# Order of the prologue's products, split of the first chunks' low parts and steps of the gate choice in a four-stage gated block

**Trace summary.** The page is one execution under the profiler, slowest core; times in us unless marked ns, Lnnn a source line. Parts: engine busy times, 40 slices in busy tenths (PEclk is TensorE's granted clock), DMA queues, the critical chain, the costliest instruction groups (busy, mean ns, idle before and its releaser), DMA issues. The chain is left out here.

```text
span 302.9 us, 6566 instructions; the slowest of 8 cores (299.0 to 302.9 us)
## 1 busy us (share of the span) xinstructions
PE 273.2 (90%) x2669; PEld 223.3 (74%) x2669; DVE 190.5 (63%) x371; ACT 185.2 (61%) x316; POOL 166.0 (55%) x177
## 2 busy tenths in 40 slices
PE   1998786999999999999999999599999689999993
PEld 1677575878888888888888748486747367888882
DVE  3736879897568947373746465966735871774443
ACT  3573866869656686776758665576233464974550
POOL 3183496668998979788795529883106000470000
PEclk9999998999999999999999999979979958999999
DMA  7999856876776395859676624630000000000001
GB/s 198 239 270 326 303 178 174 253 243 190 257 218 216 89 310 164 253 132 225 215 209 216 204 77 134 181 107 2 0 0 2 2 2 0 3 1 2 0 2 36
DMA packets 24971, 42.66 MB, mean 141 GB/s; under 512 B 1842, under 2 KB 17260, under 8 KB 24940
## 3 DMA queue, kind: packets, MB, share of 16 engines
q1 hardware_dynamic: 24780, 42.10, 46.3%
q10 hardware_dynamic: 160, 0.14, 0.1%
HBM read 41.97 MB, written 0.26 MB: 139 GB/s over the span
## 5 line engine op out<-in xcount | busy, mean ns | idle before, releaser
L222 POOL TENSOR_TENSOR g_ws_split<-g_ws_raw,g_ws_split 128x512 bf16<-128x512 f32 x104 | 128.9, 1273 | 87.0 <-ACT g_ws_split L215 63.9
L878 PE MATMUL banks<-g_sh_zt,g_ws_split 128*128 128x256 bf16 x960 | 114.3, 274 | 7.2 <-DVE g_e_hg L938 5.0
L878 PEld LDWEIGHTS banks<-g_sh_zt,g_ws_split 128*128 128x128 bf16 x960 | 93.6, 98 | 20.7 <-DVE g_e_hg L938 6.7
L215 ACT ACTIVATE g_ws_split<-g_ws_raw 128x1024 bf16<-128x1024 f32 x72 | 72.0, 1055 | 3.5 <-DMA g_ws_raw<-in_L_xattn_Wkv 3.3
L897 PE MATMUL banks<-g_ws_split,g_e_hg 128*128 128x256 bf16 x576 | 70.6, 273 | 0.6 <-DVE g_e_hg L938 0.6
L897 PEld LDWEIGHTS banks<-g_ws_split,g_e_hg 128*128 128x128 bf16 x576 | 56.5, 98 | 7.9 <-issue 0.9
L938 DVE TENSOR_TENSOR g_e_hg<-banks,g_e_hg 128x512 bf16<-128x512 f32 x48 | 33.0, 688 | 31.9 <-ACT g_e_hg L922 31.7
L932 DVE SCALAR_TENSOR_TENSOR banks<-banks,g_eb_col,g_e_acted 128x256 f32<-128x256 f32 x64 | 28.1, 485 | 26.2 <-PE banks L878 26.2
L922 ACT ACTIVATE g_e_hg<-banks 128x512 bf16<-128x512 f32 x48 | 28.6, 596 | 21.7 <-DVE banks L932 21.2
L916 ACT ACTIVATE g_e_acted<-banks,g_eb_col 128x256 f32<-128x256 f32 x64 | 26.8, 470 | 18.9 <-PE banks L878 18.9
L222 DVE TENSOR_TENSOR g_ws_split<-g_ws_raw,g_ws_split 128x2048 bf16<-128x2048 f32 x10 | 24.4, 2440 | 0.1
(11 more groups left out here) (268 smaller groups left out, 304.2 us busy)
## 6 DMA issues: line engine op xcount, KB each, us to landing
g_ws_raw<-in_L_ffn_W SPq DMA_DIRECT2D x22, 1024.0 KB, 6.4
g_ws_raw<-in_L_ffn_w SPq DMA_DIRECT2D x16, 512.0 KB, 4.5
g_ws_raw<-in_L_xattn_Wkv SPq DMA_DIRECT2D x4, 1024.0 KB, 9.0
g_ws_split<-in_L_ffn_W SPq DMA_DIRECT2D x2, 1024.0 KB, 22.7
g_ws_raw<-in_L_xattn_Wq SPq DMA_DIRECT2D x1, 1024.0 KB, 6.4
g_ws_raw<-in_L_xattn_Wout SPq DMA_DIRECT2D x1, 1024.0 KB, 5.2
dp_ctx<-in_ctx SPq DMA_DIRECT2D x1, 512.0 KB, 4.8
g_sh_x<-in_x SPq DMA_DIRECT2D x1, 256.0 KB, 3.4
```

The lines of the kernel that those rows point to most:

```text
L215: act.activation(self.split[:, i % self.SPLIT, 0, cols], self.source(i)[:, cols], ACT.Copy).then_inc(self.s_high, 1)
L222: last = eng.tensor_tensor(self.split[:, i % self.SPLIT, 1, cols], self.source(i)[:, cols], self.split[:, i % self.SPLIT, 0, cols], ALU.su ...
L878: mm = pe.matmul(self.S.ps[:, bank, i * T:(i + 1) * T], self.in_weights(which, wp)[:, k, m * P:m * P + P], self.S.zt[:, ap, k, :], start=( ...
```

**Old kernel.**

| what | value |
|---|---|
| time, median of 3 runs | 304.23 us (304.23 to 304.4) |
| profiled execution: its time, its span on the slowest core | 304.59 us, 302.9 us |
| TensorE busy (share of the span) | 273.2 us (90%) |
| VectorE, ScalarE, GpSimd busy | 190.5, 185.2, 166.0 us |
| TensorE busy from 16 to 24, 24 to 32, 32 to 40 us (of 8 each) | 8.00, 7.14, 5.79 us |
| TensorE busy from 40 to 50 and 50 to 60 us (of 10 each) | 7.42, 9.32 us |
| TensorE busy from 90 to 150 us (of 60) | 59.01 us |

**Computes.**

```python
x = x + tanh(g_xattn[0]) * depool(layernorm(x), ctx, lens, W_in, ...)  # decay-weighted pick of ctx + norm(x) @ W_in
x = x + tanh(g_ffn[0])   * moe0(layernorm(x))       # 8 experts, top 2, silu gate: (silu(xW1+b1) * (xW0+b0)) W2 + b2
x = x + tanh(g_xattn[1]) * cross(layernorm(x), ctx) # 16 heads, keys and values from ctx (512 wide) through Wkv
x = x + tanh(g_ffn[1])   * latent_moe(layernorm(x)) # attention, then 8 experts, top 2, gelu
```

**Patch.** The input products come ahead of all key products; the row spread moves to an earlier place and to bank 7. Constant products (`keep_clock`) are put between the first small products. The keys go in six calls of one pass each, the last of them behind the first pair of the expert loop. The low part of chunk 0 goes from GpSimd to VectorE; of chunks 2 and 3 GpSimd makes the first half and VectorE the second; that of chunk 4 goes from GpSimd to VectorE. The key copies start one step later, and the gate choice is cut into `choose` and `settle`, over steps 1 to 4 in place of 0 and 1.

```diff
+    def shared(self, i):
+        return i in (self.FFN0, self.FFN0 + 1)
     def on_vector(self, i):
-        if i < self.FFN0 + 3:
-            return i in (self.FFN0, self.FFN0 + 1)
+        if i < self.FFN0:
+            return i == self.KEYS
...
+    def first_half_low(self, pool, i):
+        pool.wait_ge(self.s_high, 2 * i + 1)
+        self.low_part(pool, i, 0, self.WIDTH // 2, self.WIDTH // self.PIECES).then_inc(self.s_lowp, 1)
+    def second_half_low(self, dve, i):
+        dve.wait_ge(self.s_high, 2 * i + 2)
+        self.low_part(dve, i, self.WIDTH // 2, self.WIDTH, self.WIDTH // 2).then_inc(self.s_lowv, 1)
...
+    def settle(self, dve, turn):
+        link, row, top = self.S.link, self.row, self.top
+        kept = (self.best, self.second)[turn]
+        dve.wait_ge(self.s_desc, 1)
         link(dve.tensor_tensor(kept[:, :, :], kept[:, :, :], self.desc[:, :].unsqueeze(1).broadcast_to([P, NT, E]), ALU.mult))
         link(dve.tensor_reduce(top[:, :], kept[:, :, :], AX.X, ALU.max))
         link(dve.tensor_tensor(kept[:, :, :], kept[:, :, :], row(top[:, :]), ALU.is_equal))
...
@@ scalar engine
             dp.squares(act)
+            dp.root(act, 1)
+            S.want_table(act, ACT.Tanh)
             for b in range(NT):
                 kv.context_high(act, b)
-            dp.root(act, 1)
-            split(0)
             dp.gates(act)
             dp.decays(act)
             dp.copy_turned(act)
+            split(0)
             split(1)
...
-                if n < 4:
-                    kv.keys_high(act, n)
-                if n == 3:
+                if 1 <= n < 5:
+                    kv.keys_high(act, n - 1)
+                if n == 5:
                     gate0.turned_difference(act)
...
@@ tensor engine
+            S.keep_clock(pe, 6, 3)
             dp.turn_columns(pe)
             dp.sum_lengths(pe)
+            S.keep_clock(pe, 6, 4)
             dp.count_hits(pe)
+            S.keep_clock(pe, 6, 1)
             dp.sum_steps(pe)
             kv.turn(pe)
+            dp.spread_rows(pe)
             dp.turn_tokens(pe)
             dp.turn_weights(pe)
-            dp.spread_rows(pe)
-            S.keep_clock(pe, 7, 4)
-            kv.keys(pe, 0, low=False)
+            S.keep_clock(pe, 6, 4)
             dp.products(pe)
-            kv.keys(pe, 1, low=False)
+            kv.keys(pe, 0, 0)
+            kv.keys(pe, 0, 1)
+            kv.keys(pe, 1, 0)
             n0.turn(pe)
             biases.turn(pe, COLB)
-            kv.keys(pe, 0, low=True)
-            kv.keys(pe, 1, low=True)
+            kv.keys(pe, 1, 1)
+            kv.keys(pe, 0, 2)
             gate0.logits(pe)
             for n in range(N0 + LAG):
                 if n < N0:
                     ffn0.up(pe, n)
+                if n == 0:
+                    kv.keys(pe, 1, 2)
...
@@ vector engine
             dp.context(dve)
             dp.picks(dve)
+            dp.scale_weights(dve)
             dp.bias(dve)
+            W.low(dve, Stream.KEYS)
             dp.residual(dve)
             n0.normalise(dve, on_vector=True)
             n0.low(dve)
+            W.second_half_low(dve, Stream.FFN0)
             gate0.split(dve)
-            W.low(dve, Stream.FFN0)
+            W.second_half_low(dve, Stream.FFN0 + 1)
             gate0.shifted(dve)
-            W.low(dve, Stream.FFN0 + 1)
...
-                if n < 4:
-                    kv.keys_low(dve, n)
-                if n in (0, 1):
-                    gate0.choose(dve, n)
-                if n == 1:
+                if 1 <= n < 5:
+                    kv.keys_low(dve, n - 1)
+                if n in (1, 3):
+                    gate0.choose(dve, n // 2)
+                if n in (2, 4):
+                    gate0.settle(dve, n // 2 - 1)
+                if n == 4:
                     gate0.differ(dve)
-                if n == 4:
+                if n == 5:
                     gate0.two_weights(dve)
```

More of the change, by code:

```diff
@@ L215, in high, with low_part @@
         act.activation(self.split[:, i % self.SPLIT, 0, cols], self.source(i)[:, cols], ACT.Copy).then_inc(self.s_high, 1)
+    def low_part(self, eng, i, first, last, width):
+        for at in range(first, last, width):
+            cols = slice(at, at + width)
+            low = eng.tensor_tensor(self.split[:, i % self.SPLIT, 1, cols], self.source(i)[:, cols],
+                                    self.split[:, i % self.SPLIT, 0, cols], ALU.subtract)
+        return low
     def low(self, eng, i):
         eng.wait_ge(self.s_high, 2 * (i + 1))
[L219 to L224, removed]
+        if self.on_vector(i):
+            self.low_part(eng, i, 0, self.WIDTH, self.WIDTH).then_inc(self.s_lowv, 1)
+        else:
+            self.low_part(eng, i, 0, self.WIDTH, self.WIDTH // self.PIECES).then_inc(self.s_lowp, 1)
+    def first_half_low(self, pool, i):
[4 more added lines that the diff above has]
+        self.low_part(dve, i, self.WIDTH // 2, self.WIDTH, self.WIDTH // 2).then_inc(self.s_lowv, 1)
     def ready(self, eng, i):
-        mine = self.on_vector(i)
-        eng.wait_ge(self.s_lowv if mine else self.s_lowp, sum(self.on_vector(j) == mine for j in range(i + 1)))
+        if self.on_vector(i) or self.shared(i):
+            eng.wait_ge(self.s_lowv, sum(self.on_vector(j) or self.shared(j) for j in range(i + 1)))
+        if not self.on_vector(i):
+            eng.wait_ge(self.s_lowp, sum(not self.on_vector(j) for j in range(i + 1)))
     def part(self, i, a, k, at=0):
@@ L236 @@
 class Depool:
-    WINB, IDXB, ZB, OUTB = 0, 1, 2, 3
+    WINB, IDXB, ZB, OUTB, ROWB = 0, 1, 2, 3, 7
     CONSTS = 11
@@ L277, in __init__ @@
         (self.s_len, self.s_win, self.s_ctx, self.s_rows, self.s_index, self.s_counted, self.s_decay, self.s_wT,
-         self.s_wTs, self.s_ssq, self.s_z, self.s_zt, self.s_ztc, self.s_pick, self.s_out, self.s_var, self.s_root) = (
+         self.s_wTs, self.s_ssq, self.s_z, self.s_zt, self.s_ztc, self.s_pick, self.s_out, self.s_var, self.s_root, self.s_unspread) = (
             c.sem(n) for n in ("len", "win", "ctx", "rows", "index", "counted", "decay", "wT", "wTs", "ssq", "z", "zt",
-                               "ztc", "pick", "out", "var", "root"))
+                               "ztc", "pick", "out", "var", "root", "unspread"))
     def load(self, sp):
@@ L360, in spread_rows @@
         pe.matmul(S.ps[:, self.OUTB, 0:4], S.ones_row[:, :], self.graw[:, :], start=True, stop=True).then_inc(self.s_counted, 1)
-        pe.wait_ge(self.s_index, self.DIFF)
-        pe.matmul(S.ps[:, self.IDXB, :], S.ones_row[:, :], self.rows[:, :, :].rearrange("a r d -> a (r d)"),
+        pe.matmul(S.ps[:, self.ROWB, :], S.ones_row[:, :], self.rows[:, :, :].rearrange("a r d -> a (r d)"),
                   start=True, stop=True).then_inc(self.s_counted, 1)
@@ L472, in context @@
             dve.scalar_tensor_tensor(out=self.cg[:, b, :], in0=self.ctx[:, b, 0:D], scalar=self.rctx[:, b:b + 1],
-                                     in1=self.S.ps[:, self.IDXB, 0:D], op0=ALU.mult, op1=ALU.mult)
+                                     in1=self.S.ps[:, self.ROWB, 0:D], op0=ALU.mult, op1=ALU.mult)
     def picks(self, dve):
@@ L484, in bias @@
         dve.wait_ge(self.s_counted, 6)
-        self.S.link(dve.tensor_scalar(self.bin_row[:, :], self.S.ps[:, self.IDXB, D:2 * D], S.gates[:, 0:1], None, ALU.mult))
+        dve.tensor_scalar(self.bin_row[:, :], self.S.ps[:, self.ROWB, D:2 * D], S.gates[:, 0:1], None, ALU.mult).then_inc(self.s_unspread, 1)
+        dve.wait_ge(self.s_unspread, 1)
         dve.wait_ge(self.s_z, NT)
@@ L511, in attach @@
     def attach(self, depool, c):
-        self.ctx, self.s_ctx = depool.ctx, depool.s_ctx
+        self.ctx, self.s_ctx, self.s_unspread = depool.ctx, depool.s_ctx, depool.s_unspread
         self.ctxT = c.sb("ctxT", [P, 2, KC, T], BF16)
@@ L533, in context_low, with keys @@
                           ALU.subtract).then_inc(self.s_clo, 1)
-    def keys(self, pe, i, low):
-        if low:
+    def keys(self, pe, i, n):
+        wp, ap = PASSES[n]
+        if wp == 1:
             self.stream.ready(pe, Stream.KEYS + i)
         else:
-            if i == 0:
-                pe.wait_ge(self.s_clo, NT)
+            pe.wait_ge(self.s_clo if ap == 1 else self.s_chi, NT)
             pe.wait_ge(self.stream.s_high, 2 * (Stream.KEYS + i + 1))
[L544 to L554, removed]
+        for m in range(MI):
+            for j in range(2):
+                k, bank = 2 * i + j, self.KBANK + m // 2
+                if i == 0 and n == 0 and m // 2 < NT and m % 2 == 0 and j == 0:
+                    pe.wait_ge(self.s_clo, m // 2 + 1)
+                if i == 0 and n == 0 and bank == Depool.ROWB and m % 2 == 0 and j == 0:
+                    pe.wait_ge(self.s_unspread, 1)
+                mm = pe.matmul(self.S.ps[:, bank, (m % 2) * T:(m % 2 + 1) * T],
+                               self.stream.part(Stream.KEYS + i, wp, 2)[:, j, m * P:m * P + P], self.ctxT[:, ap, k, :],
```

(22 more changed lines are left out.)

**Predicted.** Up to the first expert products it took TensorE's in-order queue and the norm chain as the bound. Prologue -3.4 us plus loop +1 us gave -2.4 us: 301.8 us, range 299.2 to 304.4.

**Outcome.** The edit cost 0.72% of the run time.

The changed kernel takes 306.0 us (median of 17 runs) against 304.01 us for the kernel before: a ratio of 1.0072, 95% interval 1.0057 to 1.0087. It is slower by 2.0 us where a gain of 2.4 us was forecast.

The account below looks back on a forecast made before the run.

Parts of the forecast that it names:

- The input products ahead of the keys: Prologue: input products go first, operands ready near 17 us, so the residual starts near 20.5 us instead of 24.22.
- The key products then fill the norm chain: Prologue: 80 remaining key products ahead of the gate logits fill it; first expert product near 31.3 us instead of 34.2.
- a lead of 3.4 us: Second half of the first expert pair: the place at 37.90 us before was expected at 34.5.
- The prologue's term of -3.4 us: Part of the forecast sum up to the first expert pair: 3.4 us earlier.
- The 2.21 us wait for a low part goes: First expert pair: the wait at 37.90 us for VectorE goes, since GpSimd computes half in parallel.
- the 16 later key products: Behind the first expert pair: the key products left over cost TensorE 1.83 us.
- Dealing out the choice: Expert loop: spreading VectorE's gate choice removes most of a 2.44 us TensorE wait and slow products behind, about 3.8 us.
- the key-copy wait: Expert loop, before the third down product: TensorE waits at least 1.7 us, estimated 3.7 plus 1.4 for the slow clock.
- the loop nets a loss near 1 us: Expert loop: the gain from the choice against the cost of the later key copies, +1 us in the sum.
- Behind the loop's start: Rest of the expert stage: TensorE bound, so the lead is kept; no size of its own.
- Its way to a slower time: Input products at half pace (+2 us) and key-copy wait 2 us longer: 305.8 us; slower overall had chance 0.14.

**Why the prediction was wrong.**

The main cause of the 2.0 us: the change gives TensorE two new waits, 2.49 us for the second norm and 3.69 us for the last key copy, and behind each its granted clock falls to 1.2 GHz on most cores. They stand in place of the waits of 2.21 and 2.44 us of the kernel before, where the clock fell between 36 and 64 us on 7 of 8 cores. In the profiled execution it fell between 24 and 36 us on 5 of 8 cores, where it fell on none in the kernel before, and between 36 and 64 us a core spent 4.6 us at that level on average, where it had spent 3.0. Constant products put into these two waits, with nothing moved forward, brought the changed kernel from 306.0 to 302.67 us. That is below the 304.0 us of the kernel before, so the clock behind these waits costs more than the whole loss. A core spent 29.0 us at the lower clock in the changed kernel, 23.9 in the kernel before and 19.9 with the waits filled.

The filled waits do not show that the reordering by itself gains: the kernel before has falls of its own, and the same products were not tried in it. An estimate speaks against much of a gain: over the cores of the changed kernel 0.31 us of span go with each us at the lower clock, so 5.1 us more of it are worth 1.6 us, where the mean span grew by 1.47. Two single cores speak for a gain: the only core of the changed kernel without a fall up to 190 us came to the last sum of the first expert stage at 169.8 us, the only such core of the kernel before at 171.5. So whether it gains stays open.

Point by point:

- *The input products ahead of the keys bring the residual (their sum into x) near 20.5 us.* Right: 20.45, in place of 24.22.
- *The key products then fill the norm chain, and the first expert product starts near 31.3; a lead of 3.4 us at the second half of the first pair.* This step failed. It took the norm chain at its old length. Started earlier, the chain runs beside GpSimd's low part of chunk 1, and its one-element steps with two tensor inputs rose from 0.35 and 0.23 us a group to 1.84 and 2.19. TensorE ran dry for 2.49 us, its clock fell, 32 key products took 6.09 us instead of 3.67, and the first expert product started at 36.88 on the slowest core, at 33.06 on core 3, whose clock did not fall there, and at 33.8 as a mean of 8 cores, where the kernel before has 33.6: no lead was left. With GpSimd held back until the norm was done, the steps took 0.35 and 0.23 us again, and the key products 3.67. The prologue's term of -3.4 us was +1.1 us: with the loop's order put back as before, and only the prologue changed, the kernel took 305.13 us (0.6 to 2.3 us above the kernel before by the interval).
- *The 2.21 us wait for a low part goes, and the 16 later key products cost 1.83 us.* Right: no such wait, and 1.91 us.
- *Dealing out the choice removes most of VectorE's hold on TensorE; the key-copy wait takes 3.7 us plus 1.4 for the clock; the loop nets a loss near 1 us.* The terms were right: the wait on the low part fell from 2.44 to 0.46 us, and the key-copy wait was 3.69 us with 2.74 us for 12 products in place of 1.47. Putting the loop's order back gained 0.9 us, which fits but is no more than the scatter of these executions.
- *Behind the loop's start the stage is bound by TensorE and keeps the lead.* The first half held in the changed kernel: TensorE was busy for 45.9 of the 46 us from 64 to 110 us on every core (44.2 to 45.0 in the kernel before). But there was next to no lead to keep at the loop's start, and a larger one would not have lasted whole: with the key-copy wait taken away a wait of 3.1 us appeared at 98.76 us, on VectorE's low part of a pair.
- *Left out:* the time is that of the slowest of 8 cores, and a clock fall does not come on every core. Core 3 had both waits and no fall behind them, and a span of 297.9 us; core 5 had falls behind both, and 303.2. The prediction's sum counted one fall, behind the key-copy wait, and none behind the norm. Its way to a slower time, 305.8 us, was input products at half pace and a key-copy wait longer by another 2 us. That this lies near 306.0 is luck: the key-copy wait did not grow beyond its 3.69 us, and the clock fell at the input products on cores 0 and 4 only; on core 5, the slowest, they ran at their old pace (four in 1.03 us), and the slow stretch came behind the norm. Falls at the input products, behind the norm and in the loop's start together make 8.0 us a core at the lower clock between 15 and 64 us, against 3.0 in the kernel before: nearly all of the difference of 5.1.
- *Also left out:* 0.40 us more outside the longest span. It went away when GpSimd got one more wait that holds up nothing (1.68 us outside in place of 2.13, in one run), and in the two kernels in which GpSimd waits for the norm there (1.76 and 1.75), so it seems to hang on GpSimd's program and not on when the work is done. What in the program does it stays open.

The Trainium skill bears on the failed step: its page "SBUF — State Buffer", section "Who interferes with whom", says that a VectorE instruction with two SBUF inputs contends with a GpSimd instruction that reads SBUF, and that one with a single such input outside certain modes does not. The trace agrees: up to 1190 ns for the steps with two tensor inputs, 149 ns beside GpSimd for those with one.

Two rivals were tried. That the slow norm is the whole loss falls: with the norm fast again the kernel took 305.68 us (1.0034 to 1.0071 of the kernel before). That the loop's order with its key-copy wait is the whole loss falls as well: with the old order and the new prologue it took 305.13 us (1.0019 to 1.0076). With the key-copy wait alone moved two steps later it took 305.46 (0.9997 to 1.0073), which by itself would not settle it. Removing either wait moved part of the waiting elsewhere and left the clock falling there (27.7 us at the lower level without the norm's wait, 25.7 without the key copies'); removing both gave 304.15 us and 23.9.

**What to carry to other kernels.**

When a chain is moved earlier, look at what will run beside it then: VectorE's small steps with two tensor inputs cost several times more beside GpSimd's tensor work (up to 1190 ns in place of 220 here), and a lead of 3.8 us was gone in one norm. A wait of TensorE has two prices, the waiting and the slower clock behind it, and on eight cores the slowest one pays both; so look at the granted clock of every core and not of one. Where a wait cannot be taken away, idle products in it may be worth more than shortening it: here 26 of them in two waits gave 3.3 us, where removing both waits gave 1.85.

**What the runs showed of the hardware.**

- Waits of 2.70 and 3.68 us left the granted clock at 1.00 on core 3, while waits of 2.49 and 3.69 us let it fall to 0.50 on core 5, in one execution of one program. Waits of 1.50 and 1.90 us on cores 2 and 7 were followed by the fall too (their 32 key products took 5.33 us). Whether a wait costs the clock differs from core to core, and not by the length of the wait alone. The Trainium skill's page "TensorE: Matmul & The Clock Gate", section "What's actually happening", says that the point of the change is not tied to the kernel's start and varies from run to run. That fits a difference between cores, but no run here shows that it comes from this.
- One VectorE step on 128 x 1 elements took 1190 ns beside a GpSimd tensor operation (7.30 us for 6 of them, 1.22 each) and 211 to 220 ns without: it can cost about one whole GpSimd operation. Not only steps with two tensor inputs are hit: a cast of 128 x 16, with one, took 1.13 us on all 8 cores while GpSimd's next low part ran, and 0.16 in the kernel before, where GpSimd was idle then.
- One more wait in GpSimd's program, which holds nothing up, went with a time outside the longest span of 1.68 us (one run) in place of 2.13.
